# A graph layer and a Mamba-2 block: state matmuls in all four quadrants of TensorE, x in four contiguous parts, calls in a new order

## The diff under test

Before, the second half of y (j = 1) lay beside the first in the bank `p_y`, and each state matmul used the 64 rows that match its 64 output columns, so only two of the four 64x64 quadrants of TensorE were in use. Now the second half lies in the first 128 columns of the chunk's `p_tg` bank, over the transposes, and for it the rows of the state are swapped, so that the four matmuls use four different quadrants. The head order of the last two heads is swapped in `xdd` and in `minus`, which has a fifth plane for it. `chunk_in` of chunk n now waits for `skip` of chunk n-2, where it waited for `decayed_g` and `operands` of chunk n-2. x comes from the host as four contiguous arrays, one for each of its four loads. The lists of calls of TensorE, VectorE, ScalarE and GpSimd are in a new order.

```diff
-        xdd = sb("xdd", [P, 2, 2, 2, HD])
+        xdd = sb("xdd", [P, 2, H, HD])
-        minus = sb("minus", [P, 16, HD], BF16)
+        minus = sb("minus", [P, GC, H + 1, HD], BF16)
+        def y_of(n, j):
+            return p_tg[n % 2] if j else p_y
...
-                    sp.dma_start(x1[:, part, :], x[:, part, :]).then_inc(x_in[i], 16)
+                    own = slice(j * P * F, X_CUT[i + 1] * P * F)
+                    sp.dma_start(x1[:, part, :], x[own].rearrange("(p c f) -> p c f", p=P, f=F)).then_inc(x_in[i], 16)
...
             for part in range(3):
-                g_.affine_select(out=minus[:, :, :], in_=minus[:, :, :], compare_op=ALU.not_equal, fill=-1.0,
-                                 base=-16 * part, pattern=[[-1, 16], [0, HD]], channel_multiplier=1).then_inc(zeroed, 1)
+                g_.affine_select(out=minus[:, :, 0:H, :], in_=minus[:, :, 0:H, :], compare_op=ALU.not_equal, fill=-1.0,
+                                 base=-16 * part, pattern=[[-H, GC], [-1, H], [0, HD]], channel_multiplier=1)
+                g_.affine_select(out=minus[:, :, H, :], in_=minus[:, :, H, :], compare_op=ALU.not_equal, fill=-1.0,
+                                 base=-16 * part - 2, pattern=[[-H, GC], [0, HD]], channel_multiplier=1).then_inc(zeroed, 1)
...
-                g_.tensor_tensor(xdd[:, cb, :, :, :].rearrange("p h j d -> p j h d"),
-                                 xdtb[:, cb, 0:H, :].rearrange("p (j h) d -> p j h d", h=2),
-                                 over(Lx[:, cb, :, P - 1].rearrange("p (j h) -> p j h", h=2), 3, HD),
+                g_.tensor_tensor(xdd[:, cb, :, :], xdtb[:, cb, 0:H, :], over(Lx[:, cb, :, P - 1], 2, HD),
                                  ALU.mult).then_inc(xdd_done, 1)
...
             def skip(h, c):
-                    ins = v_.scalar_tensor_tensor(xc, xc, dcol[:, j:j + 1], p_y[:, j * P:(j + 1) * P],
-                                                  ALU.mult, ALU.add)
+                    ins = v_.scalar_tensor_tensor(xc, xc, dcol[:, j:j + 1], y_of(n, j)[:, 0:P], ALU.mult, ALU.add)
...
             def decay_e(h, c):
-                                    minus[:, c * H + 2 * j:c * H + 2 * j + 2, :].rearrange("r h d -> r (h d)"),
+                                    minus[:, c, 3 * j:3 * j + 2, :].rearrange("r h d -> r (h d)"),
...
             def chunk_in(h, c):
-                wait(pe, m_done, n - 1)
-                wait(pe, xdt_done, n - 1)
+                wait(pe, yst_done, n - 1)
...
             def chunk_out(h, c):
                 for j in range(2):
                     for hh in range(2):
-                        half_y = p_y[hh * HD:(hh + 1) * HD, j * P:(j + 1) * P]
-                        t_.matmul(half_y, xdtb[:, cb, 2 * j + hh, :], Mx[:, cb, 2 * j + hh, :], start=(j == 0), stop=False,
-                                  skip_group_check=True)
+                        t_.matmul(y_of(n, j)[hh * HD:(hh + 1) * HD, 0:P], xdtb[:, cb, 2 * j + hh, :], Mx[:, cb, 2 * j + hh, :],
+                                  start=True, stop=False, skip_group_check=True)
                 pe.wait_ge(xdd_done, n + 1)
                 for hh in range(2):
                     t_.matmul(p_y[hh * HD:(hh + 1) * HD, 2 * P:3 * P], xdtb[:, cb, H, :],
-                              xdd[:, cb, hh, :, :].rearrange("p j d -> p (j d)"), start=False, stop=True, skip_group_check=True)
+                              xdd[:, cb, hh:H - hh:3 - 2 * hh, :], start=False, stop=True, skip_group_check=True)
                 pe.wait_ge(ce_done, n + 1)
                 for j in range(2):
                     for hh in range(2):
-                        rows = slice(hh * HD, (hh + 1) * HD)
-                        ins = t_.matmul(p_y[rows, j * P:(j + 1) * P], state[rows, cb, j, :], CE[rows, cb, j, :],
+                        kept = (hh + j) % 2
+                        rows = slice(kept * HD, (kept + 1) * HD)
+                        ins = t_.matmul(y_of(n, j)[hh * HD:(hh + 1) * HD, 0:P], state[rows, cb, j, :], CE[rows, cb, j, :],
                                         start=False, stop=True, skip_group_check=True)
...
@@ the last calls of TensorE
             decay_l(3, 1)
-            project(3, 3)
-            chunk_out(2, 3)
-            decay_e(3, 0)
             output(1)
             chunk_in(3, 0)
             decay_e(3, 1)
             chunk_in(3, 1)
+            chunk_out(3, 0)
             decay_l(3, 2)
-            chunk_out(3, 0)
+            squares(2)
             chunk_in(3, 2)
-            squares(2)
             chunk_out(3, 1)
             decay_e(3, 2)
             decay_l(3, 3)
+            decay_e(3, 3)
             chunk_in(3, 3)
-            decay_e(3, 3)
             chunk_out(3, 2)
```

More of the change, by code:

```diff
@@ L622, in _ @@
             mirrored(1)
-            table(ACT.Exp, 3)
+            mirrored(2)
             relu(7)
-            mirrored(2)
-            table(ACT.Exp, 1)
             relu(8)
+            mirrored(3)
             relu(9)
-            mirrored(3)
+            mirrored(4)
             relu(10)
-            mirrored(4)
             mirrored(5)
+            relu(11)
             mirrored(6)
-            relu(11)
+            relu(12)
             mirrored(7)
-            relu(12)
+            mirrored(8)
             relu(13)
-            mirrored(8)
             mirrored(9)
             mirrored(10)
+            mirrored(11)
             relu(14)
-            mirrored(11)
+            relu(15)
             mirrored(12)
             mirrored(13)
+            relu(16)
             mirrored(14)
-            relu(15)
-            relu(16)
+            mirrored(15)
             relu(17)
-            mirrored(15)
             mirrored(16)
@@ L652, in _ @@
             mirrored(18)
+            relu(18)
             mirrored(19)
-            relu(18)
+            table(ACT.Exp, 7)
             mirrored(20)
+            relu(19)
             mirrored(21)
-            relu(19)
             mirrored(22)
             mirrored(23)
+            relu(20)
             mirrored(24)
-            relu(20)
             mirrored(25)
             mirrored(26)
+            relu(21)
             mirrored(27)
-            relu(21)
             mirrored(28)
@@ L688, in _ @@
             exp_l(0, 0)
-            silu_x(0, 0)
+            table(ACT.Silu, 0)
             silu_z(0, 1)
             silu_x(0, 2)
+            silu_x(0, 0)
             norm2(1)
-            silu_x(0, 1)
             silu_z(0, 0)
             normed_t(1)
-            table(ACT.Silu, 0)
+            silu_x(0, 1)
             exp_e(0, 0)
             exp_dt(1)
-            tap3(1, 0)
             graph_product(2)
             exp_l(0, 1)
+            tap3(1, 0)
+            exp_e(0, 1)
+            exp_l(0, 2)
+            cum_t(1)
             tap3(1, 2)
[L703 to L706, removed]
             tap3(1, 1)
             exp_l(0, 3)
-            table(ACT.Silu, 2)
+            exp_e(0, 2)
             silu_z(1, 1)
+            norm2(2)
             silu_x(1, 0)
-            norm2(2)
             silu_z(1, 0)
             normed_t(2)
+            exp_e(0, 3)
+            exp_dt(2)
             exp_l(1, 0)
-            exp_e(0, 3)
-            table(ACT.Exp, 7)
-            exp_dt(2)
+            table(ACT.Silu, 2)
+            tap3(2, 0)
             silu_x(1, 2)
             silu_x(1, 1)
-            tap3(2, 0)
+            exp_e(1, 0)
             graph_product(3)
+            cum_t(2)
             exp_l(1, 1)
-            exp_e(1, 0)
-            cum_t(2)
-            tap3(2, 2)
+            table(ACT.Exp, 1)
             square(0, 1)
@@ L742, in _ @@
             exp_dt(3)
+            table(ACT.Exp, 5)
+            exp_l(2, 0)
+            tap3(3, 0)
             exp_e(2, 0)
-            exp_l(2, 0)
             exp_l(2, 1)
-            tap3(3, 0)
             square(1, 1)
-            exp_l(2, 2)
             exp_e(2, 1)
@@ L751, in _ @@
             tap3(3, 2)
+            exp_l(2, 2)
             tap3(3, 1)
+            exp_e(2, 2)
             exp_l(2, 3)
-            table(ACT.Exp, 5)
             cum_t(3)
-            exp_e(2, 2)
+            exp_e(2, 3)
             exp_l(3, 0)
-            exp_e(2, 3)
             silu_x(3, 0)
+            silu_z(3, 1)
             silu_z(3, 0)
+            silu_x(3, 1)
             silu_x(3, 2)
-            silu_x(3, 1)
             exp_e(3, 0)
+            table(ACT.Exp, 3)
+            square(2, 0)
+            square(2, 1)
             exp_l(3, 1)
-            square(2, 1)
-            square(2, 0)
+            exp_e(3, 1)
             exp_l(3, 2)
-            exp_e(3, 1)
             exp_e(3, 2)
@@ L771, in _ @@
             exp_e(3, 3)
-            silu_z(3, 1)
+            square(3, 1)
             square(3, 0)
-            square(3, 1)
             square(4, 1)
+            table(ACT.Silu, 6)
             square(4, 0)
+            square(5, 1)
+            square(5, 0)
             table(ACT.Silu, 4)
-            square(5, 0)
-            square(5, 1)
-            table(ACT.Silu, 6)
```

(221 more changed lines are left out.)

187 lines of the change are left out of this document (92 added, 95 removed).

## What the kernel has to compute

```python
# graph layer, on layernorm(x)
A_norm = relu((A + A.T) * 0.5)
D = sum(A_norm, axis=1)
L_norm = eye(N) - D**-0.5 [:, None] * A_norm * D**-0.5 [None, :]
x = x + relu(einsum('nm,bmo->bno', L_norm, layernorm(x) @ W))
# Mamba-2 block, on layernorm(x)
z, xBC, dt = split(x_ @ W_in)
xBC = silu(conv4(xBC));  xh, B, C = split(xBC)
dt = softplus(dt + dt_bias);  xdt = xh * dt[..., None]
A_cum = cumsum(dt * A)                       # within a chunk
Y_diag = einsum('bcln,bcsn,bhcls,bcshp->bclhp', C, B, exp(segsum(dA)), xdt)
states = einsum('bcln,bhcl,bclhp->bchpn', B, exp(A_cum[..., -1:] - A_cum), xdt)
h = h * exp(A_cum[..., -1]) + states         # chunk after chunk
Y_off = einsum('bcln,bchpn,bhcl->bclhp', C, h_before, exp(A_cum))
Y = (Y_diag + Y_off + xh * D) * silu(z)
out = x + (Y * rsqrt(mean(Y * Y) + EPS) * norm_w) @ W_out @ W_lin + b_lin
```

## Where the time went without the edit

| what | value |
|---|---|
| time, median of 3 runs | 194.34 us (193.56 to 194.69) |
| time of the profiled execution, all cores | 194.49 us |
| its slowest core's span | 192.8 us (all cores 188.5 to 192.8) |
| PE / DVE / ACT / POOL busy | 158.7 (82%) / 135.1 (70%) / 121.5 (63%) / 80.4 us (42%) |
| state matmuls, line 1472 | x128, 10.5 us busy, mean 282 ns |
| matmuls of Mx, line 1462 | x128, 10.5 us busy, mean 284 ns |
| granted TensorE clock by tenths of the span | full, half in the last fortieth |

### One profiled run, no edit

The page is one execution under the profiler, slowest core; times in us unless marked ns, Lnnn a source line. Parts: engine busy times, 40 slices in busy tenths (PEclk is TensorE's granted clock), DMA queues, the critical chain, the costliest instruction groups (busy, mean ns, idle before and its releaser), DMA issues.

```text
span 192.8 us, 3405 instructions; the slowest of 8 cores (188.5 to 192.8 us)
## 1 busy us (share of the span) xinstructions
PE 158.7 (82%) x1000; PEld 99.7 (52%) x1000; DVE 135.1 (70%) x431; ACT 121.5 (63%) x313; POOL 80.4 (42%) x116
## 2 busy tenths in 40 slices
PE   0000097979999999999999999996999999999984
PEld 0000053544654665445453666563767767578874
DVE  0521857166858898342983699899999899968881
ACT  2140435374965998124598859997978897884830
POOL 7800413202333357222012144518394677369831
PEclk9999999999999999999999999999999999999995
DMA  4999999999999630000003000300003010031011
GB/s 92 307 164 315 336 307 288 307 329 315 342 269 352 228 113 3 2 0 0 0 0 82 3 0 2 85 2 0 3 0 78 7 54 2 10 79 54 3 54 54
DMA packets 11473, 22.38 MB, mean 116 GB/s; under 512 B 1216, under 2 KB 4416, under 8 KB 11456
## 3 DMA queue, kind: packets, MB, share of 16 engines
q1 hardware_dynamic: 11456, 22.17, 38.6%
HBM read 19.55 MB, written 1.05 MB: 107 GB/s over the span
## 4 chain that ended last, share of the span: by engine, by line
PE 33%; DVE 21%; DMA 15%; ACT 14%; issue 7%; POOL 4%; SPq 3%; DVEq 0%; ACTq 0%; POOLq 0%
DMA work<-in_adj_t 15%; PE bank L1335 14%; DVE graph L949 5%; PE bank L1326 4%; ACT graph L603 2%; ACT xn L544 2%; PE bank L1502 2%; ACT graph L522 2%; POOL rs L380 2%; PE bank L1405 2%; PE bank L1462 2%; PE bank L1472 2%; DVE graph L990 2%; DVE state L980 1%; SPq L304 1%
## 5 line engine op out<-in xcount | busy, mean ns | idle before, releaser
L1335 PE MATMUL bank<-graph,xd 128*128 128x512 f32 x128 | 63.0, 608 | 16.7 <-DVE xd L827 16.7
L515 ACT ACTIVATE graph<-graph 128x512 f32<-128x512 f32 (+7 forms) x26 | 19.8, 761 | 31.3 <-DVE graph L800 31.3
L1335 PEld LDWEIGHTS bank<-graph,xd 128*128 128x128 f32 x128 | 21.9, 195 | 32.9 <-DVE xd L827 19.7
L800 DVE TENSOR_TENSOR graph<-graph,work 128x512 f32<-128x512 f32 (+7 forms) x26 | 22.7, 875 | 22.1 <-DMA work<-in_adj_t 22.0
L363 POOL TENSOR_TENSOR rsd<-deg,half 128x1 f32<-128x1 f32 x16 | 10.0, 628 | 48.3 <-DVE deg L813 48.3
L949 DVE SCALAR_TENSOR_TENSOR graph<-graph,w_late 128x512 f32<-128x512 f32 x36 | 28.2, 809 | 0.1
L1326 PEld LDWEIGHTS bank<-ident,graph 128*128 128x128 f32 x120 | 14.6, 142 | 22.6 <-issue 9.1
L1326 PE MATMUL bank<-ident,graph 128*128 128x128 f32 x120 | 17.8, 278 | 10.0 <-ACT graph L515 10.0
L1405 PE MATMUL bank<-xnT,w_late 128*128 128x512 f32 x40 | 21.3, 617 | 0.0
L522 ACT ACTIVATE graph<-bank 128x512 f32<-128x512 f32 (+3 forms) x36 | 18.5, 518 | 2.5 <-PE bank L1326 2.2
L603 ACT ACTIVATE graph<-bank,ncum 128x128 f32<-128x128 f32 x64 | 18.3, 378 | 1.9 <-PE bank L1428 1.8
(11 more groups left out here) (116 smaller groups left out, 319.6 us busy)
## 6 DMA issues: line engine op xcount, KB each, us to landing
graph<-in_adj SPq DMA_DIRECT2D x5, 448.0 KB, 12.3
work<-in_adj_t SPq DMA_DIRECT2D x5, 448.0 KB, 13.6
graph<-in_adj SPq DMA_DIRECT2D x5, 384.0 KB, 13.8
work<-in_adj_t SPq DMA_DIRECT2D x5, 384.0 KB, 14.5
graph<-in_adj SPq DMA_DIRECT2D x5, 320.0 KB, 11.2
work<-in_adj_t SPq DMA_DIRECT2D x5, 320.0 KB, 13.5
graph<-in_adj SPq DMA_DIRECT2D x6, 256.0 KB, 6.1
work<-in_adj_t SPq DMA_DIRECT2D x6, 256.0 KB, 6.6
```

The source lines that it names most:

```text
L515: a_.activation(cols, cols, ACT.Relu, accum_out=rsp[:, j, slot:slot + 1]).then_inc(relu_done, 1)
L800: v_.tensor_tensor(cols, cols, at[n % RING][:, 0:(b - a) * P], ALU.add).then_inc(added, 1)
L1335: ins = t_.matmul(p_lap[q][:, :], xd[:, k, :], S_[:, k, q * LT:(q + 1) * LT], start=(k == 0), stop=(k == KT - 1))
```

## Forecast, written ahead of the run

The prediction took TensorE as nearly full in the chunks, with VectorE close behind: 194.3 - 2.0 for the quadrants + 0.7 for the new wait = 193.0 us, range 190.6 to 195.6 us.

## Timing with the edit

Change in run time: -1.4%.

The changed kernel takes 191.27 us, the median of 4 runs (190.9 to 191.5), beside 193.95 us for the kernel before (4 runs, 193.34 to 194.69): a ratio of 0.9863, with a 95% interval of 0.9813 to 0.9912. It is 1.4% faster, some 2.7 us. Some executions of a kernel run slower on a whole die (four of the eight cores) at a lower granted clock; where they occur, ratios and differences are of the others alone.

The account below looks back on a forecast made before the run.

Parts of the forecast that it names:

- the term that was set to nothing: Loads of x: contiguous x moves the same bytes, so no gain or loss was counted, 0 us.
- The quadrant term: State matmuls in 16 chunks: four quadrants at once halve the pass spacing; 2.0 us less counted.
- the bound of 3.0 us: State matmuls: 0.19 us less per chunk over 16 chunks, an upper bound since weight loads need slots; two thirds counted.
- The wait term: Next chunk's transposes: waiting for skip starts them about 0.54 us later where nothing fills the gap; 0.7 us more in all.
- the strongest way to the other side: Skip wait exposed at 14 chunks, 7.6 us less 3.0 gained: about 198.9 us; slower by over 0.5% had chance 0.21.
- Early products may use some of the 6.6 us that TensorE idles: TensorE from 20 to 60 us: the new order may fill idle time with early products; counted as nothing.

## Afterwards

### Why the prediction was right in its time, and wrong in its main term

The forecast was 193.0 us with a range of 190.6 to 195.6 us, and the time is 191.27 us: the direction and the range hold. The sum behind it, 194.3 - 2.0 for the quadrants + 0.7 for the new wait, does not: of its two terms the first was somewhat too large and the second far too large in the new order, and the two parts that it set to nothing, the layout of x and the order of the calls, measured -1.2% and +0.95% by themselves. That the total still lay 1.7 us from the measured time is in part luck.

**The main cause is the term that was set to nothing: x as four contiguous parts.** "The contiguous x moves the same bytes" is true, and the prediction stopped there. With that part alone the kernel before became 1.2% faster (ratio 0.9876, 0.9828 to 0.9923), and with x back in its old layout in the kernel after the whole gain was gone (1.0013, 0.9987 to 1.0039). In that second kernel, with rows of 8 KB out of which each load cuts its columns, some cores moved only 112 to 167 GB/s from 10 to 14 us while others moved 350 to 380 in the same program. On one of the slow ones the second load of x came 2.0 us and the adjacency piece behind it 3.1 us later than on a fast one. The kernel's time is that of the slowest core, and all eight cores of after need the same 118.2 or 118.3 us from the last add of an adjacency piece to the end, so what the slowest core gains in its loads counts in full. In the profiled executions the slowest core's last add moved from 73.2 to 70.7 us, while the earliest one hardly moved (69.0 and 68.8 us). The profile before held the sign of it: a rate of 164 GB/s in one fortieth, between 307 and 315, at a DMA busy share of 0.92, and spans from 188.5 to 192.8 us on cores that do the same work.

**The step of 8 KB between the rows of x explains the drop.** Rows padded from 8 KB to 8.5 KB, still cut into pieces, never fell below 281 GB/s in that stretch and brought the ratio to 0.9920 (0.9889 to 0.9950), from 1.0013 without padding and towards the 0.9863 of the contiguous parts. One padding was tried, and whether the rest of the gain needs the contiguous parts is open. The Trainium skill's page "DMA: Bandwidth & Descriptors", in its section "Latency and other measured facts", has a row on HBM row pitch (the step from one partition's row to the next) at large powers of two, where a pitch of 512 KiB and above cuts the rate, padding by 4 KiB restores it and padding by 192 B does not. It calls channel aliasing an inference. The runs here agree with the remedy, at a far smaller step (8 KB) and with 512 bytes of padding; they do not show what in the memory makes the drop, nor why it meets some cores and not others.

**The quadrant term was right in kind and 0.4 us too large.** The prediction reasoned that TensorE is nearly full in the chunks, so that time taken off it counts, but not all of it. It read VectorE as close behind TensorE from 130 to 160 us; with 28.53 against 27.71 us VectorE was already ahead. The chunk stage is the time from the first to the last state matmul. The eight passes went from 0.65 to 0.45 us, as the halved spacing of 54 ns said. Of the bound of 3.0 us two thirds, 2.0 us, were counted. Putting only the four quadrants back to two took 1.6 us (chunk stage 68.3 to 69.9 us; ratio 0.9955 in place of 0.9863, measured in different sessions).

**The wait term was mis-sized in both directions, since it belongs to the order.** The prediction charged 0.7 us for the transposes that now wait for skip. In the new order with two quadrants, the stage takes 69.8 us with the old bank and wait and 69.9 us with the new ones: 0.1 us, though the waits for skip that the trace of the changed kernel shows add up to 0.8 us. In the old order, quadrants, second bank and wait together take 204.3 to 206.8 us, 11 to 14 us more than the kernel before, and worse than the 198.9 us named as the strongest way to the other side: in the slower of these two runs skip stood up to 4.8 us behind and not 0.54, and the granted clock fell as well (0.88 over the chunk stage). On the second bank the Trainium skill's page "TensorEngine Tiling (Array Packing)", under "Gotcha 1: PSUM Pressure", says that different row tiles cannot access one PSUM bank simultaneously; that bears on why half of y had to move. Taken word for word it doesn't fit these runs: before the change the matmuls on the upper and on the lower 64 rows all wrote `p_y`, and their eight passes began every 54 ns, where passes over all 128 rows begin every 110 ns, so they seem to have overlapped. What the change keeps apart is the two quadrants that write the same output partitions, and no run here tried four quadrants in one bank.

**The order was taken as free, and costs.** Alone it makes the kernel before slower by 0.95% (0.64 to 1.26%). "Early products may use some of the 6.6 us that TensorE idles" did happen: after the change the idle time from 20 to 60 us is 3.4 us. But it came back later as idle time: in two cores whose loads end nearly together (72.4 and 72.6 us), the rest takes 119.7 us in the new order and 118.7 us in the old one. The order earns its place only because it makes the quadrants usable, and together they give little: the changed kernel with x back in its old layout, which has both, took 193.19 us beside 193.16 us for the kernel before.

From the last add to the end, then: +1.0 us for the order, +0.1 for bank and wait, -1.6 for the quadrants, and 118.2 us is what the slowest core after needs, against 118.7 us for a core of before at nearly full clock. The slowest core before needed 119.6 us, since it also lost 0.9 us in its last stage (8.8 us at a granted clock of 0.70, where another took 7.9 us at 0.99); no experiment was made on that. With the -2.5 us of the load these make up the 3.9 us between the two profiled spans. The median times differ by 2.7 us, so the shares in them are known less exactly.

### What to carry to other kernels

Where all cores do the same work and the time is the slowest one's, compare the cores' milestones (here the last add) before costing any engine: a spread that is already there at the end of the loads stays to the end when the later stages take the same time on every core. Look for a slice in which the DMA engines are busy but the rate is half, and try each load as one contiguous block, or with padded rows. And when a new buffer sharing makes an engine wait for another one's call, price it with the place of that call in the list, since the same bank and wait cost 0.1 us in one order and, with the shorter matmuls already counted in, over 11 us in another. A gain by cutting one engine's work can hang on such an order, so cost the parts of a change one by one.

### What the runs showed of the hardware that was not expected

- A load of 192 KB in pieces of 1.5 KB at a step of 8 KB landed after 6.5 to 10.1 us, depending on the core and the run, after 6.9 to 8.6 us from a contiguous block, and after 7.8 to 8.7 us from rows padded to 8.5 KB. Which cores were slow changed from one kernel and execution to the next (1, 2, 5, 6 in one profile, 0, 3, 4, 7 in another).
- Four 64x64 state matmuls in four quadrants took 0.45 us for eight passes, against 0.65 us in two quadrants at the same full clock; the weight loads of the eight went from 0.41 to 0.21 us.
- Where TensorE had many gaps between its calls (the new wait in the old order), the granted clock averaged 0.88 in the chunk stage of the slowest core, and 0.945 to 0.986 over the spans of the eight cores. On the slowest core it stood at half, 1.2 GHz, from 145 to 155 us, after TensorE had been busy 3.4 and 3.3 us in the two stretches of 5 us before 145. In the profiled executions of the other kernels here every core has 0.985 or above over its span.
